# Head in three groups of chunks, the early maximum ahead of the last normalisation, and one set of combining weights a chunk

### What is the reference?

```python
h = layernorm(x) * (1 + ca) + sa                      # rows of (silu(c) @ wmod)
h = h * rsqrt(mean(h * h) + eps) * norm_w             # root mean square norm
v = (h @ W_v.T).reshape(B, T, H, M)
gates = softmax((h @ W_a.T).reshape(B, T, H, M, M + 1), axis=-1)
a0, A = gates[..., 0], gates[..., 1:]
for t in range(T):                                    # the recurrence
    state = einsum('bhij,bhj->bhi', A[:, t], state) + a0[:, t] * v[:, t]
    y[:, t] = state
x = x + ga * (x_attn_in + y @ W_out.T)                # x_attn_in: the layernormed, modulated input

h = layernorm(x) * (1 + cb) + sb
w = softmax of the 4 best of (h @ router.T + bias), 0 for the other experts
gate, up = split(h @ gate_up[e].T + bias[e])          # for each expert e
act = (clip(up, -7, 7) + 1) * min(gate, 7) * sigmoid(1.702 * gate)
x = x + gb * sum_e w[e] * (act @ down[e].T + down_bias[e])
```

### Which lines change?

The head takes the chunks in three groups, 0, 1, and 2 with 3, from the load of x up to the transposition; `early_max` stands between the normalisations of the second and the third group, and the load of the exponential's table behind the second group's transposed output. `comb` is gone: the transposition takes `comb_a`, and ScalarE multiplies the down bias by 1.702 once (`dba`). The order of banks of the logits and experts is another, and so are the orders of calls on all four engines: on VectorE the turns 1 and 2 follow the normalisation of blocks 2 and 3, blocks 4 and 5 are finished before blocks 6 and 7 are begun, and the scan is interleaved with them in another way; on ScalarE modulation comes later and the logits are copied out with fewer `pads` between them; in the experts, calls change places with neighbours. The diff, cut to its core (the remaining hunks are moved calls of the same kind):

```diff
--- before.py
+++ after.py
@@ -78,8 +78,8 @@
     ("expert", 3, 7),
 ]
 RING_BANKS = [
-    5, 6, 5, 6, 4, 5, 6, 4, 5, 6, 4, 5, 6, 4, 5, 6, 4, 5, 6, 4, 5, 6, 4, 5,
-    6, 4, 5, 6, 4, 5, 6, 4, 5, 6, 4, 5, 6, 4, 5, 6, 4, 5, 6, 4, 5, 6,
+    5, 6, 5, 4, 6, 5, 4, 6, 5, 4, 6, 5, 4, 6, 5, 4, 6, 5, 4, 6, 5, 4, 6, 5,
+    4, 6, 5, 4, 6, 5, 4, 6, 5, 4, 6, 5, 4, 6, 5, 4, 6, 5, 4, 6, 5, 4,
...
@@ -194,8 +194,8 @@
         rsl = sb("rsl", [P, E])
         rsum = sb("rsum", [P, 1])
         rrec = sb("rrec", [P, 1])
-        comb = sb("comb", [P, E])
         comb_a = sb("comb_a", [P, 2, E])
+        dba = sb("dba", [E, D])
         combt = sb("combt", [E, P])
         up = sb("up", [P, NB, KI * P])
...
@@ -277,14 +277,15 @@
         ve2_ok, rs2_ok, xh2_ok, h2t_ps, h2t_ok = sem("ve2_ok"), sem("rs2_ok"), sem("xh2_ok"), sem("h2t_ps"), sem("h2t_ok")
         r_ps, rank, rex_ok, weigh = sem("r_ps"), sem("rank"), sem("rex_ok"), sem("weigh")
         combt_ps, combt_ok, b_ps, bias_ok = sem("combt_ps"), sem("combt_ok"), sem("b_ps"), sem("bias_ok")
+        dba_ok = sem("dba_ok")
         gu_ps, sg_ok, up_ok, clamp_ok = sem("gu_ps"), sem("sg_ok"), sem("up_ok"), sem("clamp_ok")
         hid_ok, dn_ps, acc_ok = sem("hid_ok"), sem("dn_ps"), sem("acc_ok")
         gy_ok, res_ok, out_st = sem("gy_ok"), sem("res_ok"), sem("out_st")
 
-        RANK, WEIGH = 4, 5
+        RANK, WEIGH = 4, 4
 
         WARM = 3
-        GROUPS = [(0, 1), (1, NCH)]
+        GROUPS = [(0, 1), (1, 2), (2, NCH)]
 
         engines = ctx.enter_context(nc.Block())
...
@@ -292,7 +293,8 @@
         def _(sp):
             sp.dma_start(x_sb[:, 0, :], x_d[:, 0, :]).then_inc(in_x[0], 16)
             sp.dma_start(wmod[:, 0:2 * D], wmod_d[:, 0:2 * D]).then_inc(in_wmod, 16)
-            sp.dma_start(x_sb[:, 1:NCH, :], x_d[:, 1:NCH, :]).then_inc(in_x[1], 16)
+            sp.dma_start(x_sb[:, 1, :], x_d[:, 1, :]).then_inc(in_x[1], 16)
+            sp.dma_start(x_sb[:, 2:NCH, :], x_d[:, 2:NCH, :]).then_inc(in_x[2], 16)
             sp.dma_start(wl[:, 0:6, :], wl_d[:, 0:6, :]).then_inc(in_wl[0], 16)
             sp.dma_start(wl[:, 6:12, :], wl_d[:, 6:12, :]).then_inc(in_wl[1], 16)
...
@@ -422,11 +424,13 @@
             first_rstd(0)
             first_rms(0)
             first_rstd(1)
+            first_rstd(2)
             first_rms(1)
+            first_rms(2)
             gate_signs()
             inputs_u(0)
+            inputs_u(1)
             fold_gate()
-            inputs_u(1)
             fold_input()
             add_inputs(0, 0)
             add_inputs(0, 1)
...
@@ -623,6 +627,9 @@
                                      ).then_inc(h2t_ok, 1)
 
             def combine_out(m):
+                if m == 0:
+                    act.wait_ge(in_dn, 80)
+                    nc.scalar.activation(dba[:, :], db[:, :], ACT.Copy, scale=ALPHA).then_inc(dba_ok, 1)
                 act.wait_ge(combt_ps, m + 1)
                 nc.scalar.activation(combt[:, :], misc(0)[0:E, :], ACT.Copy).then_inc(combt_ok, 1)
...
@@ -672,47 +679,49 @@
             act.wait_ge(in_nw, 16)
             nc.scalar.activation(nws[:, :], nw[:, :], ACT.Copy, scale=float(D) ** 0.5).then_inc(nws_ok, 1)
             hn_out(0)
+            squares(1)
+            squares(2)
+            act.wait_ge(in_cst, 16)
+            hn_out(1)
 
             act.wait_ge(pool_const, 2)
             nc.scalar.activation(warm_exp[:, :], euler[:, 0:1], ACT.Exp)
-            squares(1)
-            act.wait_ge(in_cst, 16)
-            hn_out(1)
+            logits_out("group", 0)
             gate_exp(0)
-            modulation_out()
-            logits_out("group", 0)
-            logits_out("group", 1)
-            first_v_out()
+            hn_out(2)
             gate_exp(1)
             gate_up_bias()
+            first_v_out()
+            logits_out("group", 1)
+            modulation_out()
             logits_out("group", 2)
+            logits_out("group", 3)
             columns_out()
-            logits_out("group", 3)
-            begin(0, 0)
             logits_out("group", 4)
             logits_out("pair", 0)
+            logits_out("pair", 1)
             pads(0, 0, 0)
-            logits_out("pair", 1)
-            pads(0, 0, 1)
+            begin(0, 0)
             logits_out("pair", 2)
             begin(0, 1)
+            logits_out("pair", 3)
+            pads(0, 0, 1)
+            logits_out("pair", 4)
+            gate_exp(2)
+            logits_out("pair", 5)
+            logits_out("pair", 6)
+            gate_exp(3)
+            logits_out("pair", 7)
+            logits_out("pair", 8)
...
@@ -1035,7 +1044,6 @@
 
             def combine_weights(m):
                 dve.wait_ge(weigh, WEIGH * m + 3)
-                nc.vector.tensor_scalar(comb[:, :], rsl[:, :], rrec[:, 0:1], None, ALU.mult).then_inc(weigh, 1)
                 nc.vector.tensor_scalar(comb_a[:, m % 2, :], rsl[:, :], rrec[:, 0:1], 1.0 / ALPHA, ALU.mult, ALU.mult
                                         ).then_inc(weigh, 1)
...
@@ -1089,17 +1097,20 @@
             nc.vector.tensor_copy(c_bc[:, :], c_act[:, 0:1].broadcast_to([D, P])).then_inc(c_bc_ok, 1)
             first_h(0)
             first_stats(1)
+            first_stats(2)
             first_rms_norm(0)
             first_h(1)
+            first_h(2)
             first_rms_norm(1)
             early_max()
+            first_rms_norm(2)
             late_max()
             sub_max(0)
             sub_max(1)
             row_sum(0)
             row_inverse(0)
+            row_sum(1)
             normalise(0)
-            row_sum(1)
             row_inverse(1)
             normalise(1)
             row_max(2)
@@ -1111,242 +1122,244 @@
             row_sum(3)
             row_inverse(2)
             row_inverse(3)
-            turn(1)
             normalise(2)
             normalise(3)
+            turn(1)
+            turn(2)
             row_max(4)
             row_max(5)
             sub_max(4)
             sub_max(5)
-            turn(2)
             turn(3)
+            row_sum(4)
+            row_sum(5)
+            row_inverse(4)
+            turn(4)
+            normalise(4)
+            turn(5)
+            row_inverse(5)
+            scan_sum(0)
+            normalise(5)
+            scan_turn(0)
             row_max(6)
+            scan_sum(1)
+            sub_max(6)
+            scan_turn(1)
+            turn(6)
+            scan_sum(2)
             row_max(7)
-            sub_max(6)
+            scan_turn(2)
...
@@ -1397,7 +1410,7 @@
 
             def logits(kind, q):
                 ring_free((kind, q))
-                pe.wait_ge(hnt_ok, 2)
+                pe.wait_ge(hnt_ok, 2 if kind == "group" else len(GROUPS))
                 lo, hi, tokens = LOG_GROUPS[q] + (slice(P, 2 * P),) if kind == "group" else (2 * q, 2 * q + 2, slice(2 * P, T))
                 bank, n = ring_bank((kind, q)), tokens.stop - tokens.start
...
@@ -1448,13 +1461,12 @@
 
             def turn_combine(m):
                 pe.wait_ge(weigh, WEIGH * (m + 1))
-                nc.tensor.transpose(misc(0)[0:E, :], comb[:, :], ident).then_inc(combt_ps, 1)
+                nc.tensor.transpose(misc(0)[0:E, :], comb_a[:, m % 2, :], ident).then_inc(combt_ps, 1)
 
             def down_bias(m):
-                if m == 0:
-                    pe.wait_ge(in_dn, 80)
+                pe.wait_ge(dba_ok, 1)
                 pe.wait_ge(combt_ok, m + 1)
-                nc.tensor.matmul(misc(0), combt[:, :], db[:, :], start=True, stop=True).then_inc(b_ps, 1)
+                nc.tensor.matmul(misc(0), combt[:, :], dba[:, :], start=True, stop=True).then_inc(b_ps, 1)
 
             def gate_up(m, e):
...
@@ -1483,7 +1495,7 @@
 
             def modulation():
                 pe.wait_ge(in_wmod2, 16)
-                pe.wait_ge(hnt_ok, 2)
+                pe.wait_ge(hnt_ok, len(GROUPS))
                 nc.tensor.matmul(mod_b, c_bc[:, :], wmod[:, 2 * D:6 * D], start=True, stop=True).then_inc(mod_ps, 1)
 
...
@@ -1498,13 +1510,14 @@
             turn_first_h(0)
             first_logits()
             turn_first_h(1)
-            modulation()
             logits("group", 0)
             logits("group", 1)
-            column_modulation()
+            turn_first_h(2)
             logits("group", 2)
+            modulation()
             logits("group", 3)
             logits("group", 4)
+            column_modulation()
             logits("pair", 0)
             logits("pair", 1)
             logits("pair", 2)
@@ -1521,76 +1534,76 @@
             gate_up(0, 0)
             gate_up(0, 1)
             gate_up(0, 2)
+            gate_up(0, 3)
             turn_combine(0)
-            gate_up(0, 3)
             down(0, 0)
+            gate_up(0, 4)
             down_bias(0)
-            gate_up(0, 4)
+            down(0, 1)
+            gate_up(0, 5)
+            gate_up(0, 6)
...
```

More of the change, by code:

```diff
@@ L723, in _ @@
             pads(1, 2, 1)
+            pads(1, 3, 0)
+            pads(1, 3, 1)
+            step_out(2, 1)
+            step_out(3, 0)
```

(133 more changed lines are left out.)

240 lines of the change are left out of this document (94 added, 146 removed).

### Where does the old version spend its time?

How to read it: one execution, slowest core, us unless ns; L and a number is a source line. 1 busy time by engine, 2 the same in 40 slices (tenths; PEclk the granted TensorE clock), 3 DMA queues, 4 the chain that set the end, 5 groups by cost and what they waited for, 6 DMA issues and landing times. The chain is left out here.

```text
span 167.1 us, 9691 instructions; the slowest of 8 cores (165.5 to 167.1 us)
## 1 busy us (share of the span) xinstructions
PE 137.2 (82%) x4142; PEld 125.7 (75%) x4142; DVE 138.9 (83%) x412; ACT 103.2 (62%) x304; POOL 57.4 (34%) x137
## 2 busy tenths in 40 slices
PE   0786678982668999878989993899999999799992
PEld 0555577662568899878989892799898999689881
DVE  1354997989999999979997898769999999984663
ACT  3243394998986623999343333198688778645970
POOL 2142079503401124213222221326272654527330
PEclk9999978997555555555555555569999999999999
DMA  4850000001114666643121221000000000000000
GB/s 67 237 172 0 0 4 0 2 0 37 37 39 130 193 188 206 201 147 130 67 69 67 69 94 40 0 0 4 2 0 0 22 0 4 16 0 20 0 0 16
DMA packets 8243, 9.51 MB, mean 57 GB/s; under 512 B 1434, under 2 KB 6178, under 8 KB 8226
## 3 DMA queue, kind: packets, MB, share of 16 engines
q1 hardware_dynamic: 7794, 9.24, 18.0%
q10 hardware_dynamic: 432, 0.07, 0.3%
HBM read 5.14 MB, written 0.26 MB: 32 GB/s over the span
## 5 line engine op out<-in xcount | busy, mean ns | idle before, releaser
L1421 PE MATMUL ps<-left_factors,turned 32*32 32x17 f32 x3584 | 53.7, 210 | 10.1 <-PEq L1417 8.6
L1421 PEld LDWEIGHTS ps<-left_factors,turned 32*32 32x32 f32 x3584 | 51.8, 148 | 12.2 <-issue 12.0
L1467 PE MATMUL ps<-h2t,gu_sb 128*128 128x128 f32 x256 | 35.3, 292 | 0.0
L1467 PEld LDWEIGHTS ps<-h2t,gu_sb 128*128 128x128 f32 x256 | 32.9, 205 | 0.6
L406 POOL TENSOR_TENSOR left_factors<-left_factors,u_sb 128x8 f32<-128x8 f32 x48 | 13.0, 273 | 50.8 <-ACT left_factors L600 50.8
L644 ACT ACTIVATE up<-ps,bgu 128x128 f32<-128x128 f32 x64 | 20.0, 367 | 13.4 <-PE ps L1467 8.4
L600 ACT ACTIVATE left_factors<-ps 128x136 f32<-128x136 f32 x48 | 13.4, 287 | 19.3 <-PE ps L1421 19.0
L419 POOL TENSOR_SCALAR up<-up 128x256 f32<-128x256 f32 x32 | 15.2, 475 | 19.1 <-ACT up L644 17.9
L583 ACT ACTIVATE pad<-gates,cst_sb 128x512 f32<-128x512 f32 (+1 forms) x32 | 21.1, 702 | 0.2 <-DVE gates L932 0.2
L648 ACT ACTIVATE sg<-ps,bgu 128x128 f32<-128x128 f32 x64 | 20.2, 377 | 0.0
L1480 PE MATMUL ps<-dn_sb,hid 128*128 128x128 f32 x128 | 18.6, 283 | 1.1 <-DVE yacc L1059 0.9
(11 more groups left out here) (113 smaller groups left out, 175.1 us busy)
## 6 DMA issues: line engine op xcount, KB each, us to landing
path<-left_factors SPq DMA_DIRECT2D x28, 136.0 KB, 2.0
gu_sb<-gu SPq DMA_DIRECT2D x8, 256.0 KB, 3.1
wl_sb<-wl SPq DMA_DIRECT2D x3, 384.0 KB, 7.5
dn_sb<-dn SPq DMA_DIRECT2D x4, 256.0 KB
sg<-wmod SPq DMA_DIRECT2D x1, 256.0 KB, 8.2
out<-res SPq DMA_DIRECT2D x4, 64.0 KB, 1.6
x_sb<-x SPq DMA_DIRECT2D x1, 192.0 KB, 4.9
sg<-wmod SPq DMA_DIRECT2D x1, 128.0 KB, 4.1
```

The costliest lines, as they stand in the source:

```text
L1421: last = nc.tensor.matmul(step_bank(half)[rows, c, :], turned[rows, slot, half * RUNS + c, :], left[rows, slot, half, c, :], start=True, s ...
L1467: last = nc.tensor.matmul(bank[:, q * P:(q + 1) * P], gu[:, e, q * P:(q + 1) * P], h2t[:, m % 2, :], start=True, stop=True)
```

### How fast was the old version?

| what | value |
| --- | --- |
| time before, median of 3 runs | 168.93 us (168.75 to 169.06) |
| the profiled execution's own time | 168.95 us |
| its span on the slowest core | 167.1 us |
| spans of the eight cores | 165.5 to 167.1 us |
| busy: TensorE / VectorE / ScalarE / GpSimd | 137.2 / 138.9 / 103.2 / 57.4 us |
| matmuls of the recurrence's steps (L1421) | 3584, 53.7 us busy, 10.1 us idle before them |
| matmuls of gate and up (L1467) / down (L1480) | 35.3 / 18.6 us |
| granted clock, slices of 4.18 us | 1.0 to 0.8 up to 38 us, 0.5 to 0.6 up to 104 us, then 0.9 to 1.0 |

### What was expected?

VectorE was taken as the bound up to 60 us, and TensorE as nearly fully busy from 120 us. Head 1.7, recurrence 1.0, experts and weights 0.3: 3.0 us off 168.93 us gives 165.9 us, range 163.8 to 168.3 us.

### What happened to the run time?

Run time went up by 1.1%.

The changed kernel takes 170.72 us (median of 4 runs, 170.40 to 171.38) against 168.84 us before: the ratio is 1.0108, with a 95% interval of 1.0082 to 1.0134. It is slower by 1.9 us, where 3 us less were forecast.

What follows compares the result with a forecast made beforehand.

Steps and rivals of the forecast that it cites:

- busy share from 120 us: Experts, from 120 us: TensorE is busy 19.69 of 20 us, so the new orders can give only tenths.
- the way to a slower kernel: Second turn, late modulation and pads stall TensorE's recurrence, or half clock lasts into experts: about 169.5 us; chance of slower 0.09.
- The head: Start to early maximum: VectorE waits for chunk 1 alone and two normalisations no longer stand ahead; 1.7 us off.
- logits all done at 14.54 us: Head: TensorE ends all first logits at 14.54 us, ahead of the maximum's start at 15.63 us.
- The recurrence: TensorE waits 8.6 us in 16 places; turning steps 4 and 5 ahead of maxima recovers perhaps 1.0 us.
- The weights: Dropping the second table saves four small VectorE operations against one ScalarE operation more; 0.3 us together with the experts' orders.
- The experts: New orders of the experts from 120 us give only tenths; 0.3 us together with the weights.

### Why was the prediction wrong?

The forecast was 165.9 us, from 1.7 us in the head, 1.0 us in the recurrence and 0.3 us in the experts and weights; 170.72 us were measured.

**The main cause.** The new order of calls behind the recurrence costs the time. With head and recurrence changed but the experts' calls in their old order the kernel took 166.58 us, so this order costs 4.1 us (3.9 us by the ratios to the kernel before); under the old head it took 174.45 us against 168.91 us with the weights changed alone. The order of banks has no part in it: the kernel of 166.58 us has the new one, that of 174.45 us the old. The place is the stretch from the first gate-and-up matmul to the router of chunk 2, which runs beside the last part of the scan: 31.3 us instead of 27.3 us. Putting back the old order there alone brought the stretch to 27.5 us and the time to 167.9 us. In that stretch TensorE's waits grew from about 0.7 us to 3.75 us (1.20, 0.55, 0.29, 1.60 and 0.11 us); 0.45 us more is one call of `down` that now stands ahead of the router instead of behind it.

**What the waits are.** All but the 0.29 us stand behind the output projection of the next chunk. From there a chain runs through four engines: statistics on VectorE, a copy on ScalarE, a reciprocal root on GpSimd, the normalisation on VectorE, the transposition on TensorE. In the kernel of 166.58 us TensorE had 3.6 us of the current chunk's expert matmuls between projection and transposition, and did not wait ahead of the transposition (core 5):

```profile
110.04 0.39 PE L1448 MATMUL ps<-hh,cst_sb 128*128 128x128 f32 x2
110.26 1.06 PE L1480 MATMUL ps<-h2t,gu_sb 128*128 128x128 f32 x8
111.16 1.26 PE L1493 MATMUL ps<-dn_sb,hid 128*128 128x128 f32 x8
112.25 1.06 PE L1480 MATMUL ps<-h2t,gu_sb 128*128 128x128 f32 x8
113.14 1.06 PE L1493 MATMUL ps<-dn_sb,hid 128*128 128x128 f32 x8
114.04 0.27 PE L1453 MATMUL ps<-cst_sb,go 128*128 128x128 f32 x1
```

The changed order runs gate-and-ups ahead and issues the projection behind the last of them, so that two calls of `down`, 0.45 us each, are left ahead of the transposition for chunk 1, and one for chunk 2. With each engine in a fixed order, VectorE first waits for the late projection (0.42 us for chunk 1), and the sum that TensorE's next `down` needs stands behind those statistics; then TensorE waits (1.20 us). The Trainium skill, page "PSUM — Partial Sum Buffer", section "Engine vs sequencer instructions", says that the queues of ScalarE, VectorE and GpSimd are strictly first in, first out, and that matmuls start in program order; the traces agree: twelve idle matmuls, put ahead of the waiting ones, ran in these waits and cut them from 3.75 to 1.1 us, while without them TensorE started nothing there.

**What is shown of this, and what is not.** Shown: it is not TensorE's load, since twelve more matmuls (2.7 us) whose results nobody reads, put into the waits, left the stretch at 31.3 us. It is not VectorE's load in two of its long operations, since 1.7 us less work there took 0.5 us off and left the waits of 1.20 and 1.60 us as they were; VectorE's work inside the chain was not changed by itself. It is not the place of the two sums that TensorE waited for, since with them earlier the wait moved on to the transposition (1.47 us) and the time stayed at 171.0 us. And it is hardly the gate-and-up kept back behind the transposition, which is worth 0.3 us in the kernel of 166.58 us. What is left is the order of hand-overs around the projection. That too little TensorE work stands behind it is read from the timelines; a run that put the projections of chunks 1 and 2 and their statistics, root and normalisation earlier, all else in the new order, took 173.45 us. There the moved calls held up others, so that TensorE waited 3.7 to 4.6 us in the stretch, and on six cores the clock fell to half for 6.8 us of it. So it did not settle this.

**The clock.** On seven of eight cores the granted clock falls from full to half (2.4 to 1.2 GHz) for about 3.4 us near 136 us; before it stayed full from 109 to 112 us nearly to the end. With the waits filled by idle matmuls it stays full on all eight cores, and the part from the router of chunk 2 to that of chunk 3 takes 15.0 instead of 15.8 us. So the fall needs the waits, but they do not bring it each time: on the eighth core, and on five of eight with 1.7 us less VectorE work, TensorE waited 1.20 and 1.60 us as well and the clock stayed full. It is a second, smaller part of the loss, 0.8 us in the spans, and the measured times don't show it, 170.54 us with the waits filled and the same ratio of 1.0108. The Trainium skill, page "TensorE: Matmul & The Clock Gate", section "A second HAM failure mode: psum-queue depth-cycling", says that in one kernel frequent small idle times between groups of matmuls made the clock go up and down; that agrees with the changed kernel, in whose stretch no single wait was longer than 1.6 us.

**The step that failed.** The prediction took TensorE's busy share from 120 us, 19.69 of 20 us, to mean that the new orders could give only tenths there. That a busy engine leaves little to gain may stand; that it leaves nothing to lose was wrong. In the same 20 us TensorE was busy 17.45 us in the changed kernel. Its share had been high while the old order covered a chain of hand-overs, and the new one uncovered it, for chunk 1 even ahead of the 20 us that the prediction looked at (waits of 1.20 and 0.55 us up to 120.25 us). The prediction named waits in the recurrence and a clock that stays low into the experts as the way to a slower kernel; neither came. The clock was back at 107 to 110 us, 4 to 6 us behind the first gate-and-up, before at 109 to 112 us, 3 to 6 us behind it; on the slowest core before it was at 0.50 from 104 to 109 us, so it did not rise at 104 us, as the table of the profile before has it.

**Term by term.** The head: 1.7 us were forecast to the early maximum. In the profiled execution the median core gained 0.8 us and the slowest 0.5 us, because chunk 1's root came early enough but the maximum then waited for the logits, whose matmuls ran at the slow rate up to 13 to 14 us on six of eight cores. The row that the prediction read, logits all done at 14.54 us, was of a core on which they ran fast; on the two such cores of the changed kernel the maximum starts at 11.90 and 12.33 us, 1.9 us or more ahead of any core before (14.2 to 15.6 us). So the saving was there, and it was missed where it counts, on the slow cores. A further 1.0 us came between maximum and recurrence, from the shorter way through the logits, and was not forecast apart. The recurrence: 1.0 us of its waits were to go; it takes 63.3 instead of 63.6 us, and TensorE waits 8.9 us in it, before 8.6 us. The longest wait shrank from 2.9 to 1.4 us, but the others grew by more. Head and recurrence together, measured with the experts in the old order and against the kernel with the weights changed alone, are worth 2.3 us, of 2.7 us forecast; that this comes close is in part luck, as the head gave its share in another place and the recurrence little. The weights: with one set alone the time was 168.91 us, ratio 1.0004, so this part of the 0.3 us is nothing. The experts: expected at part of those 0.3 us, they cost 4.1 us.

### What carries over to other kernels?

A high busy share in a stretch may say that its order is good, not that any order would be: before a reordering is called harmless, find the chains that go over several engines and count how much work of the busiest engine stands between their two ends in the new order. Where each engine takes its instructions in order, a wait that is cured at one link can appear at the next, as 1.20 us at a sum became 1.47 us at the transposition here, so test such a change by putting the whole old order back for one stretch, and give each part of a combined change its own run: here a gain of 2.3 us and a loss of 4.1 us came in one.

### What did the runs show of the hardware?

The first logits are the same 18 matmuls, 36 in the trace, in all kernels here, and take 4.3 us on some cores and up to 6.4 us on others, in one execution and whichever kernel it is. On core 5 of the changed kernel those issued before 13 us mostly lasted 421 ns and those after 14.2 us 275 ns; on core 0 the median of all was 275 ns (engine, operation, number, shortest, median and longest in ns):

```profile
L1388 PE MATMUL ps<-hnt,wl_sb x12: 421/421/579, 10.3 to 12.8; 128*128 128x128 f32 x12
...
L1388 PE MATMUL ps<-hnt,wl_sb x20: 274/275/364, 13.9 to 16.1; 128*128 128x128 f32 x20
```

```profile
L1388 PE MATMUL ps<-hnt,wl_sb x36: 275/275/377, 8.9 to 12.9; 128*128 128x128 f32 x36
```

421 and 275 ns are also what gate-and-up matmuls of the same shape last at a granted clock of 0.50 and of 1.00 (104 to 108 us and 110 to 113 us). So in the first microseconds the clock comes up at a time that differs from core to core by some 5 us, and with the new head the slowest core, which sets the time, is the one on which it comes last: core 5 of the changed kernel (14.1 us), and likewise in each of the seven other profiled kernels with that head. With the old head it is not so: the slowest core of the kernel before ran its first logits in 4.29 us, and its maximum waited for the root.
